# Local attention in blocks of 64 queries by 128 keys, with wide mask products, a ring of banks and packed head outputs

**Trace summary.** The page is one execution under the profiler, slowest core; times in us unless marked ns, Lnnn a source line. Parts: engine busy times, 40 slices in busy tenths (PEclk is TensorE's granted clock), DMA queues, the critical chain, the costliest instruction groups (busy, mean ns, idle before and its releaser), DMA issues. The chain is left out here.

```text
span 4002.4 us, 54773 instructions
## 1 busy us (share of the span) xinstructions
PE 3343.4 (84%) x19386; PEld 1787.0 (45%) x19386; DVE 2261.2 (56%) x3582; ACT 1833.7 (46%) x3319; POOL 440.9 (11%) x470
## 2 busy tenths in 40 slices
PE   6999995596999999999999945699954799999754
PEld 3667662263233333333333324366632466666512
DVE  6433342364878787777878601244446656665275
ACT  4545442340576766766667621122221334443256
POOL 0011111002001101001010024300032000000001
PEclk8999997797899999999999976899976899999985
DMA  7534333755344635445353134111124111111011
GB/s 221 128 81 93 80 63 114 265 183 118 46 58 63 97 59 81 69 74 81 47 73 53 28 111 184 58 46 45 47 80 142 42 39 59 62 44 39 21 50 42
DMA packets 281985, 328.59 MB, mean 82 GB/s; under 512 B 82697, under 2 KB 235922, under 8 KB 279428
## 3 DMA queue, kind: packets, MB, share of 16 engines
q1 hardware_dynamic: 267652, 282.16, 30.5%
q0 software_dynamic: 14080, 43.01, 3.9%
HBM read 222.05 MB, written 101.75 MB: 81 GB/s over the span
## 5 line engine op out<-in xcount | busy, mean ns | idle before, releaser
L1429 DVE TENSOR_REDUCE xa_half_max<-xa_pA 128x1 f32<-128x801 f32 (+1 forms) x1024 | 973.5, 986 | 258.9 <-PE xa_pA L1318 215.2
L1407 ACT ACTIVATE xa_probs<-xa_pB 128x512 f32<-128x512 f32 (+1 forms) x1664 | 887.6, 600 | 409.9 <-PE xa_pB L1328 407.0
L1318 PE MATMUL xa_pA<-xa_kx,xa_qx 96*128 96x512 bf16 (+2 forms) x2048 | 539.3, 346 | 67.0 <-DVE xa_half_max L1429 36.4
L1328 PE MATMUL xa_pB<-xa_qx,xa_kx 99*128 99x512 bf16 (+1 forms) x1664 | 558.0, 382 | 4.8 <-ACT xa_probs L1407 4.8
L1342 PE MATMUL xa_pO<-xa_probs,xa_v 128*32 128x512 f32 (+1 forms) x3328 | 443.9, 604 | 4.4
L1318 PEld LDWEIGHTS xa_pA<-xa_kx,xa_qx 96*128 96x128 bf16 x2048 | 150.2, 98 | 582.5 <-DVE xa_half_max L1429 415.7
L1328 PEld LDWEIGHTS xa_pB<-xa_qx,xa_kx 99*128 99x128 bf16 (+1 forms) x1664 | 164.4, 99 | 229.5 <-ACT xa_probs L1407 102.4
L770 DVE TENSOR_REDUCE wa_negmax<-wa_pA 128x4 f32<-128x768 f32 x128 | 122.2, 957 | 243.4 <-PE wa_pA L608 240.7
L1762 PE MATMUL et_p<-ek_w,et_xT 128*128 x568 | 257.6, 596 | 1.2 <-ACT et_xT L1800 1.1
L2190 PE MATMUL mx_pS<-mx_cn,mx_pT 128*128 128x256 f32 (+1 forms) x832 | 191.0, 387 | 13.8 <-ACT mx_probs L2312 13.8
L2170 PE MATMUL mx_pS<-mx_cT,mx_qk 128*128 128x512 f32 (+1 forms) x512 | 183.2, 510 | 7.0 <-ACT mx_qk L2259 7.0
(11 more groups left out here) (322 smaller groups left out, 4933.7 us busy)
## 6 DMA issues: line engine op xcount, KB each, us to landing
xa_kx<-kx_parts SPq DMA_DIRECT2D x192, 200.1 KB, 7.7
kx_parts<-pc_parts SPq DMA_DIRECT2D x64, 303.0 KB, 3.2
wa_kq<-k_parts SPq DMA_DIRECT2D x192, 72.0 KB
mx_cT<-in_cT SPq DMA_DIRECT2D x8, 1601.0 KB
vx<-pc_vs SPq DMA_DIRECT2D x50, 256.0 KB
wa_qq<-q_parts SPq DMA_DIRECT2D x192, 64.0 KB
xa_qx<-qx_parts SPq DMA_DIRECT2D x192, 64.0 KB, 8.2
xa_v_raw<-vx SPq DMA_DIRECT2D x32, 384.0 KB
```

The source lines that it names most:

```text
L1318: mm = pe.matmul(pA[h][:, at - lo:at - lo + w], qx[0:SPLIT, hg, j, qt * P:(qt + 1) * P], kx[0:SPLIT, hg, j, at:at + w], start=True, stop=True)
L1328: pe.matmul(bank(what)[0:m, :], kx[0:ROWS_B, hg, j, kt * P:kt * P + m], qx[0:ROWS_B, hg, j, :], start=True, stop=True).then_inc(scored, 1)
L1407: act.activation(probs[0:m, slot_of(u, kt, j), :], bank(("second", u, kt, j))[0:m, :], ACT.Exp).then_inc(exped, 1)
L1429: dve.tensor_reduce(half_max[:, tile, h:h + 1], pA[h][:, 0:HALF[h + 1] - HALF[h]], AX.X, ALU.max, negate=True).then_inc(half_maxed, 1)
```

**Old kernel.**

| what | value |
|---|---|
| median of 3 runs (lowest, highest) | 4007.77 us (4004.85, 4010.38) |
| the profiled execution, its time | 4004.07 us |
| its span, mean granted TensorE clock | 4002.4 us, 0.914 |
| TensorE busy over the span | 3343.4 us (84%) |
| VectorE, ScalarE, GpSimd busy | 2261.2, 1833.7, 440.9 us |
| products of probs and v in local attention, first and last start | 121.3 and 609.2 us |
| TensorE busy from 300 to 400 us | 95.64 us, at a granted clock of 0.99 |
| VectorE, ScalarE busy in that stretch | 38.64, 50.83 us |

**Computes.**

```python
q, k, v = (x @ W.T).reshape(B, S, 16, 16)            # B=8, S=512, one W each
scores = q k / sqrt(16) + slope[h] * (pos_q - pos_k)
scores = where(abs(pos_q - pos_k) <= 32, scores, -inf)
out = (softmax(scores) @ v).reshape(B, S, 256)
x = layernorm(x + out @ Wo.T)
x = layernorm(x + cross_attention(x, ctx) )          # ends in out @ Wo.T + bo
...
```

**Modification.** Every item now consists of two blocks of 64 queries by the 128 keys that they can see. Keys on the partitions fill one bank of 512 columns per item, so there is one exponential for each item in place of two. One mask product of 512 columns opens the bank, where each score product had its own. The tiles of v that start at odd multiples of 64 keys are made by DMA within the core. The maxima of a group are turned by one transpose and placed by three DMAs. The second scores, v, the turned maxima, the outputs and the turns take the next of three shared banks; the first scores have three banks of their own and probs times v two. Keys and queries have eight slots. The loop over batches is written out. In both attentions, GpSimd's DMAs pack the output's channels into two chunks of 128 rows before the scaling and the output product.

```diff
-KPART = (0, 0, 1, 1, 0, 2)
-QPART = (0, 1, 0, 1, 2, 0)
+KPART = (0, 0, 0, 1, 1, 2)
+QPART = (0, 1, 2, 0, 1, 0)
...
-        self.terms = terms or (lambda par, k: [(self.oT[:, par, h, k * P:(k + 1) * P], self.woP[:, h, :])
-                                               for h in range(HG)])
+        self.terms = terms or (lambda par, k: [(self.oc[:, c, k * P:(k + 1) * P], self.wo[:, c, :])
+                                               for c in range(KC)])
...
+        for a in range(2):
+            for j in range(HPG):
+                at = a * (P // 2) + j * DK
+                pool.dma_start(self.oc[at:at + DK, :, :],
+                               self.oT[j * VT:j * VT + DK, par, :, :].rearrange("p (c a) t -> p a c t", a=2)[:, a, :, :])\
+                    .then_inc(self.oc_moved, 16)
         pool.wait_ge(self.inv_ready, b + 1)
         pool.sem_inc(self.pool_passed, 1)
         pool.dma_start(self.inv_dram.rearrange("j (r t) -> (j r) t", t=P), self.inv[:, :]).then_inc(self.inv_stored, 16)
         pool.wait_ge(self.inv_stored, b * 16 + 16)
         pool.sem_inc(self.pool_passed, 1)
-        for j in range(HPG):
-            pool.dma_start(self.spread[j * VT:(j + 1) * VT, :], self.inv_dram[j:j + 1, :].to_broadcast([VT, HG * S]))\
-                .then_inc(self.inv_spread, 16)
-        pool.wait_ge(self.inv_spread, b * (16 * HPG) + 16 * HPG)
-        o = self.oT[:, par, :, :].rearrange("p h t -> p (h t)")
-        pool.tensor_tensor(o, o, self.spread[:, :], ALU.mult).then_inc(self.o_scaled, 1)
+        for a in range(2):
+            for j in range(HPG):
+                at = a * (P // 2) + j * DK
+                row = self.inv_dram[j:j + 1, :].rearrange("j (c a t) -> j a c t", a=2, t=S)[:, a, :, :]
+                pool.dma_start(self.spread[at:at + DK, :, :], row.to_broadcast([DK, KC, S])).then_inc(self.inv_spread, 16)
+        pool.wait_ge(self.oc_moved, b * (32 * HPG) + 32 * HPG)
+        pool.wait_ge(self.inv_spread, b * (32 * HPG) + 32 * HPG)
+        pool.tensor_tensor(self.oc[:, :, :], self.oc[:, :, :], self.spread[:, :, :], ALU.mult).then_inc(self.o_scaled, 1)
...
+    HALFQ = P // 2
+    U, ITEMS = B * HG, HG * QT
+    SLOTS, RING, ARING, ORING = 2 * HG, 3, 3, 2
+    VTILES = QT + 1
+    PARTS = MAXR * HPG * QT
+    SCORE_ROWS = SPLIT + POSR - MAXR
+    ALL_ROWS = SPLIT + POSR
+    LOADS = 6
+    AHEAD = 2
+
+    v_at = {4: 0, 5: 1, 6: 2, 7: 3, 8: 4}
+    out_at = {10: 0, 11: 1, 12: 2, 13: 3}
+    turn_at = {0: 0, 1: 1, 2: 2, 3: 3}
+    ROWS_AT, INVERT_AT, NORMALIZE_AT = 1, 4, 15
+
+    def steps_at(u, qt):
+
+        b, k = u // HG, u % HG * QT + qt
+        steps = []
+        if k in v_at and b + 1 < B:
+            steps.append(("v", b + 1, v_at[k]))
+        if k in out_at and b >= 1:
+            steps.append(("close", b - 1, ("out", out_at[k])))
+        if k in turn_at and b >= 2:
+            steps.append(("close", b - 2, ("turn", turn_at[k])))
+        if qt == ROWS_AT and u + 1 < U:
+            steps.append(("rows", u + 1))
...
+        pA = [mem.ps(f"pA{k}", [P, HPG, P]) for k in range(ARING)]
+        pB = [mem.ps(f"pB{k}", [P, 512]) for k in range(RING)]
+        pO = [mem.ps(f"pO{k}", [P, S]) for k in range(ORING)]
...
+        def wait_bank(pe, what):
+
+            n = number[what] - RING
+            if n < 0:
+                return
+            user = last_use[n]
+            if user[0] == "second":
+                pe.wait_ge(exped, user[1] * QT + user[2] + 1)
+            elif user[0] == "rows":
+                pe.wait_ge(rows_copied, user[1] + 1)
+            elif user[0] == "v":
+                pe.wait_ge(v_copied, user[1] * VTILES + user[2] + 1)
+            else:
+                t.wait_freed(pe, close_count(*user[1:]))
...
+            def place_rows(u):
+                sp.wait_ge(rows_copied, u + 1)
+                for i in range(MAXR):
+                    sp.dma_start(qq[SCORE_ROWS + i:SCORE_ROWS + i + 1, u % SLOTS, :, :].rearrange("a j (q t) -> a (j q) t", t=P),
+                                 max_rows[i * HPG * QT:(i + 1) * HPG * QT, u % 2, :]).then_inc(rows_set, 16)
+
+            def shift_v(b):
+
+                sp.wait_ge(v_copied, (b + 1) * VTILES)
+                after(sp, pv_done, (b - 1) * ITEMS)
+                sp.dma_start(v[0:HALFQ, b % 2, 1:2 * QT:2, :, :], v[HALFQ:P, b % 2, 0:2 * QT:2, :, :]).then_inc(v_shifted, 16)
+                sp.dma_start(v[HALFQ:P, b % 2, 1:2 * QT:2, :, :], v[0:HALFQ, b % 2, 2:2 * QT + 1:2, :, :]).then_inc(v_shifted, 16)
...
+            for u in range(U):
+                b, hg = u // HG, u % HG
+                if u + HG < U:
+                    load_keys(u + HG)
+                if u + 1 < U:
+                    place_rows(u + 1)
+                if u + HG < U:
+                    load_queries(u + HG)
+                if hg == 0 and b + 1 < B:
+                    load_x(b + 1)
+                if hg == 2 and b + 1 < B:
+                    shift_v(b + 1)
...
+        def windows(qt):
+
+            return [(w, slice(qt * P + w * HALFQ, qt * P + (w + 1) * HALFQ), slice(qt * P + w * HALFQ, qt * P + w * HALFQ + P))
...
             if qt == 0:
-                pe.wait_ge(kq_loaded[hg], b * (KQ + 16) + KQ)
-            after(pe, maxed, n - 1)
+                pe.wait_ge(kq_loaded[sl], (u // SLOTS + 1) * (2 * LOADS * 16))
+                if u == HG:
+                    pe.wait_ge(const_copied, 32)
+            after(pe, maxed, n - ARING + 1)
+            to = pA[n % ARING]
+            pe.matmul(to[:, :, :], g.identb[:, :], mask[:, 0, edge_of(qt), :, :], start=True, stop=False, skip_group_check=True)
             for j in range(HPG):
-                out = pA[qt % 2][:, j // 2, j % 2 * WIN:(j % 2 + 1) * WIN]
-                pe.matmul(out, qq[0:ROWS, hg, j, qt * P:(qt + 1) * P], kq[0:ROWS, hg, j, qt * P:qt * P + WIN],
-                          start=True, stop=False)
-                mm = pe.matmul(out, g.identb[:, :], mask[:, edge_of(qt), :], start=False, stop=True)
+                for w, queries, keys in windows(qt):
+                    mm = pe.matmul(to[w * HALFQ:(w + 1) * HALFQ, j, :], qq[0:SCORE_ROWS, sl, j, queries],
+                                   kq[0:SCORE_ROWS, sl, j, keys], start=False, stop=True, skip_group_check=True)
             mm.then_inc(first_scored, 1)
...
+        def second_scores(pe, u, qt):
+            sl, what = u % SLOTS, ("second", u, qt)
             if qt == 0:
-                pe.wait_ge(rows_set, b * (2 * HG) + 2 * hg + 2)
-            for i, (lo, hi) in enumerate(((0, P), (P, WIN))):
-                after(pe, exped, b * (ITEMS * SCORED) + k * SCORED + i - 1)
+                pe.wait_ge(rows_set, (u + 1) * (16 * MAXR))
+            wait_bank(pe, what)
+            to = bank(what)[:, :].rearrange("p (j w t) -> p j w t", j=HPG, w=2)
+            pe.matmul(bank(what)[:, :], g.identb[:, :], mask[:, 1, edge_of(qt), :, :], start=True, stop=False, skip_group_check=True)
+            for j in range(HPG):
+                for w, queries, keys in windows(qt):
+                    mm = pe.matmul(to[:, j, w, :], kq[0:ALL_ROWS, sl, j, keys], qq[0:ALL_ROWS, sl, j, queries],
+                                   start=False, stop=True, skip_group_check=True)
+            mm.then_inc(scored, 1)
+
+        def times_v(pe, u, qt):
+            n, b, hg = u * QT + qt, u // HG, u % HG
+            pe.wait_ge(exped, n + 1)
+            if qt == 0:
+                after(pe, t.o_copied, u - ORING + 1)
+                if hg == 0:
+                    pe.wait_ge(v_shifted, (b + 1) * 32)
+            for w, queries, keys in windows(qt):
                 for j in range(HPG):
-                    out = pB[i][0:hi - lo, j * P:(j + 1) * P]
-                    pe.matmul(out, kq[0:ROWS, hg, j, qt * P + lo:qt * P + hi], qq[0:ROWS, hg, j, qt * P:(qt + 1) * P],
-                              start=True, stop=False)
-                    mm = pe.matmul(out, mask[:, edge_of(qt), lo:hi], g.identb[:, :], start=False, stop=True)
-                mm.then_inc(scored, 1)
-
-        def times_v(pe, b, par, k):
-            hg, qt = k // QT, k % QT
-            pe.wait_ge(exped, b * (ITEMS * SCORED) + k * SCORED + SCORED)
-            if qt == 0:
-                after(pe, t.o_copied, b * HG + hg)
-            if isinstance(b, int) and b == 0 and k == 0:
-                t.wait_freed(pe, SHIFTED)
-            for i, m in enumerate((P, P // 2)):
-                for j in range(HPG):
-                    mm = pe.matmul(pO[j * VT:(j + 1) * VT, qt * P:(qt + 1) * P],
-                                   v[0:m, par, qt + i, hg * HPG + j, :], probs[0:m, k % 2, i, j * P:(j + 1) * P],
-                                   start=(i == 0), stop=(i == 1), skip_group_check=True)
+                    mm = pe.matmul(pO[u % ORING][j * VT:(j + 1) * VT, queries], v[:, b % 2, 2 * qt + w, hg * HPG + j, :],
+                                   probs[:, n % 2, j, w, :], start=True, stop=True, skip_group_check=True)
             mm.then_inc(pv_done, 1)
 
```

(178 more changed lines are left out.)

282 lines of the change are left out of this document (114 added, 168 removed).

**Estimate beforehand.** TensorE was taken to bound local attention: 118 us of item work, 33 of outputs and 10 of bank waits, less 8 of new waits, gave about 153; with 25 from cross attention, 4008 - 153 - 25 = 3830 us, range 3780 to 3890.

**Effect.** Faster: a run takes 3.5% less time than it did.

The changed kernel takes 3867.48 us (3861.25 to 3867.90 in 4 runs) against 4008.58 us before: a ratio of 0.9646, 95% interval 0.9629 to 0.9662, or 141 us less.

What follows compares the result with a forecast made beforehand.

Steps and rivals of the forecast that it cites:

- TensorE as the bound: Local attention's main stage: TensorE bounds it, busy 96 of the 100 us from 300 on, 3.81 us per item.
- its work as the source of the gain: Local attention: TensorE's listed work per item falls from 2.8 to 1.9 us, 0.92 less, 118 us over 128 items.
- The second scores: Local attention, per item: one mask product of 512 columns and eight small products, 0.60 us where they took 1.14.
- the products with v: Local attention, per item: probs times v estimated at 0.6 us, where they took 0.72 before.
- the cadence of small products: TensorE's distance between starts: about 0.06 us at 128 columns and 0.045 us for the small products with v.
- The first scores: Local attention, per item: one mask product of 512 columns and eight products, 0.65 us where they took 0.69.
- The waits on the single shared bank: Local attention: TensorE's waits on the one shared bank give perhaps 10 us.
- New waits: Waits on the packed output's longer chain of DMAs and on the rows of maxima take back some 8 us.
- The packed output's longer chain: The longer chain of DMAs behind the packed output, one of two sources of the 8 us of new waits.
- The prediction's counter-case: Maxima's DMA, queued among loads, lands after 12 us: over 17 us a group, kernel near 4040 us; slower had chance 0.04.
- The packed outputs: Output products halve: 33 us less in local attention; in cross attention up to 33 us, counted as 25.
- VectorE and ScalarE stay below TensorE: Local attention: VectorE stays below TensorE, busy 39 of 100 us, its reduction reading a third less; ScalarE got no figure.

**Why the prediction was right, and the two terms that it missed.**

The main cause of the gain is that TensorE, which bounded local attention (busy 455.5 of 488 us), got much less to do for each item of four heads by 128 queries: 1.5 us in place of 2.8, read off the distances between starts (second scores 1.14 to 0.46, products with v 0.72 to 0.36, turned maxima 0.27 to 0.04, first scores 0.69 to 0.65). What counts is streamed columns. The old second scores streamed 128 queries once for the piece of 128 keys and once more, at the same 0.06 us a product, for the piece of 64; with 64 queries by the 128 keys that they see, every column of the second scores is streamed once. Leaving the second piece's scores, exponentials and products with v out of the old kernel, with GpSimd's scaling left out of both sides so that it could not hide the effect, took 112 us off the time. With the scaling kept, the same cut took off only 49 us, since TensorE then waited 40 us more for GpSimd and its granted clock fell from 0.98 to 0.91. Putting the narrow mask products back into the new kernel, 14 more products for each item, cost only about 14 us: the wide masks are not what made it faster. The turned maxima (0.23 us an item, 29 us) and the waits on the old single shared bank (19 us, gone after) are read from the traces; no run put them back alone.

The prediction was 3830 us, range 3780 to 3890, with TensorE's work falling and cross attention gaining a little; 3867 us were measured. Point by point:

- TensorE as the bound, and its work as the source of the gain: right before the change; after it TensorE waits for DMAs too. The work was mis-sized, however. It was predicted to fall by 0.92 us per item (118 us), and fell by 1.3 (about 168 us). The second scores were put at 0.60 us and took 0.46, the products with v were put at 0.6 and took 0.36. The failed step is the cadence of small products: 0.045 us for the eight of the second scores, where 64 columns go at 0.03 us, and 0.6 us for the products with v, which is 0.0375 for each of 16 records, where they start 0.0225 us apart.
- The first scores were put at 0.65 us and took 0.65, by luck: the prediction's own terms, a mask product of 0.25 us and eight products at 0.06, make 0.73. Measured were 0.31 for the mask and 0.34 for the eight, 0.043 each, with 64 output rows each.
- The Trainium skill (TensorE: Matmul & The Clock Gate, Back-to-back issue gap) gives an isolated gap of N / 2.4 + 2.5 ns, 56 ns at 128 columns, with a floor near 25 ns at 64 and fewer, and about 81 ns at 128 columns for a stream of products that each load weights. Here each of these products loads weights of its own, and the traces agree with the isolated gap and not with the 81 ns: 59 ns at 128 columns before the change, and 32 ns at 64 columns with narrow mask products in the new kernel.
- The waits on the single shared bank, put at 10 us: 19 us, and gone.
- New waits, put at 8 us: this is the term that failed, the other way. TensorE's idle time in the stretch rose by 80 us, from 32 to 113. 53 us are waits for the maxima, now placed by DMA, 28 us for the next x, and 19.5 us one wait for the whole of x, ahead of the second group's maxima; neither wait for x was in the prediction. The packed output's longer chain, which was, cost 5.4 us. The prediction's counter-case had named the placing by a DMA among the loads, but asked how long that small DMA takes to land. It landed in 2.2 us in the median. What came late, once a batch, was its issue: 3.2 to 6.3 us behind the copy, at the one looked at closely behind six loads of keys that took 6.6 us to issue while v's shifted tiles were moving. Those seven waits are 36 of the 53 us.
- What stands behind those waits is the traffic of the loads together with the time to issue them. With the placing moved to ScalarE's queue the time did not fall (ratio 0.9654 against 0.9646): the rows then landed 4.1 us after issue, and their issue held up the exponentials. With keys and queries loaded for the first eight groups only, 55 us fell away. With x loaded batch by batch, 18 us did. How much of the 55 us is the bytes and how much SyncE's time to issue them was not separated further.
- The granted clock, not in the prediction: it fell from 0.98 to 0.84 in the stretch, and behind the longer waits products run at 1.2 GHz (eight of them in 0.45 us, against 0.24 at 2.4 GHz). The recorded busy time therefore understates how much work went away. As an estimate, the 168 us and the halved outputs (112 records fewer at 0.24 us, 27 us) make 195 us at the full clock, where the busy time fell by 172: some 23 us would be the clock's.
- The packed outputs were put at 33 us for local attention and 25 for cross attention. Undoing the packing cost 43 us, of which 24 are cross attention's stretch; that term was right. The local one was worth 13, 6 in the stretch and 7 behind it: undone, TensorE had 13 us more to do in the stretch but idled 7 us less, so about half of the work saved there is waited away.
- VectorE and ScalarE stay below TensorE: right, 161 and 123 us busy of 396.

The two misses partly cancelled. In the stretch 50 us more work went away than forecast, but the idle time, which the forecast let fall by 2 us, rose by 80, and the clock took some 23 (the estimate above): 55 us less than forecast. About 15 us more than forecast came in ahead of the stretch and behind it. The total ended 37 us above the forecast, inside its range. The direction and its cause were right, the two terms that make up the size were both wrong, and that the sum came so near owes something to luck.

**What to carry to other kernels.**

In a stage bounded by TensorE, count the columns that it streams, not its products or its output rows: a piece with half the keys on the output partitions costs as much as a whole one, and a block cut so that every query column is streamed once is what pays. When a stage gets a fifth shorter, charge its DMA traffic against the new, shorter time, and look for small transfers on the critical path that stand behind bulk loads; moving them to another issuing engine does not take them off the shared DMA engines. An engine off the critical path, here GpSimd's scaling, becomes the next limit: when 119 us of TensorE's work were left out of the old kernel, its local attention got only 56 us shorter, as waits for GpSimd grew by 40 us and the granted clock fell from 0.98 to 0.91.

**What the runs showed of the hardware.**

Issuing a DMA took longer while the DMA engines were busier: in the changed kernel six loads of keys took 2.8 us of SyncE's time at a DMA share of 0.60 and 6.6 at 1.02, and with the maxima placed from ScalarE's queue three transfers of 4 KB took it 1.8 us at 0.52 and 5.2 at 1.00. Products that write different quarters of the output's partitions overlap: sixteen records of f32 products with 64 columns and 32 output rows started 0.022 us apart (0.36 us in all), and with 128 columns 0.045 us apart, where f32 products of 256 columns over all 128 output rows take 0.24 us a record (four in 0.96 us), so that 64 columns would be 0.06 us by their share.
